# Gate and up products: partial sums written back into PSUM, the last two products accumulated on them

## What was changed

M5 is copied out of bank d by ACT (`keep_m5`), as M1 is. U3 = M7 + U2 is written back into bank c. The quadrant U3 + M5 goes to SBUF as `CG[up]`, with M5 read from the copy. U2 + M5 is written by DVE into bank b. m4 is now accumulated on U3 in bank c and m3 on U2 + M5 in bank b, so that these banks then hold finished quadrants: silu and the multiplication read them there, and the two later additions of DVE are gone. The waits are changed with it: m4 waits for the quadrant U3 + M5 to have been formed, since it was read from bank c, and m3 for the write to bank b.

```diff
 # DVE
-            e.tensor_add(U3[:, :], bank(ffn_bank(u, "c")), U2[:, :]).then_inc(v_u3, 1)
-            e.wait_ge(t_m5, u + 1)
+            c = bank(ffn_bank(u, "c"))
+            e.tensor_add(c, c, U2[:, :]).then_inc(v_u3, 1)
+            e.wait_ge(s_m5, u + 1)
             e.wait_ge(v_u3, u + 1)
-            c22, c21, c12 = (U3, U3, U3) if up else CG
-            e.tensor_add(c22[:, :], bank(ffn_bank(u, "d")), U3[:, :]).then_inc(v_c22, 1)
+            if u >= 2:
+                e.wait_ge(v_fuse, 4 * ((u + 1) // 2) - 4 * up)
+            e.tensor_add(CG[up][:, :], c, M5C[up][:, :]).then_inc(v_c22, 1)
+            e.tensor_add(bank(ffn_bank(u, "b")), U2[:, :], M5C[up][:, :]).then_inc(v_ub, 1)
...
             if u < 47:
                 fourth_sum(u + 1)
-            e.wait_ge(t_m4, u + 1)
             if up:
-                e.wait_ge(v_fuse, 4 * p + 1)
-            e.tensor_add(c21[:, :], bank(ffn_bank(u, "c")), U2[:, :]).then_inc(v_c21, 1)
-            if up:
-                e.wait_ge(v_c21, u + 1)
-                fuse(p, 1, 0, c21[:, :], 3)
-            e.wait_ge(t_m3, u + 1)
-            if up:
-                e.wait_ge(v_fuse, 4 * p + 3)
-            e.tensor_add(c12[:, :], bank(ffn_bank(u, "d")), U2[:, :]).then_inc(v_c12, 1)
-            if up:
-                e.wait_ge(v_c12, u + 1)
-                fuse(p, 0, 1, c12[:, :], 4)
+                e.wait_ge(t_m4, u + 1)
+                fuse(p, 1, 0, bank(ffn_bank(u, "c")), 3)
+                e.wait_ge(t_m3, u + 1)
+                fuse(p, 0, 1, bank(ffn_bank(u, "b")), 4)
 # ACT
+        def keep_m5(u):
+
+            e.wait_ge(t_m5, u + 1)
+            if u >= 2:
+                e.wait_ge(v_ub, u - 1)
+            e.activation(M5C[u % 2][:, :], bank(ffn_bank(u, "d")), AFT.Identity).then_inc(s_m5, 1)
...
             if u >= 2:
                 keep_m1(u)
+            keep_m5(u)
...
-                e.wait_ge(v_c21, u + 1)
-                silu(p, 1, 0, CG[1][:, :])
-                e.wait_ge(v_c12, u + 1)
-                silu(p, 0, 1, CG[2][:, :])
+                e.wait_ge(t_m4, u + 1)
+                silu(p, 1, 0, bank(ffn_bank(u, "c")))
+                e.wait_ge(t_m3, u + 1)
+                silu(p, 0, 1, bank(ffn_bank(u, "b")))
 # PE (m6, m7 and m5 also wait for the new readers of their banks, one unit back)
         def m4(u):
-            e.wait_ge(v_u3, u + 1)
+            e.wait_ge(v_c22, u + 1)
             product(u, "c", a_raw(u, 1, 1), ts(T4), False).then_inc(t_m4, 1)
 
         def m3(u):
             e.wait_ge(v_s4, u + 1)
-            e.wait_ge(v_c22, u + 1)
-            product(u, "d", s_sum(u, 4), x2(1, 1), False).then_inc(t_m3, 1)
+            e.wait_ge(v_ub, u + 1)
+            product(u, "b", s_sum(u, 4), x2(1, 1), False).then_inc(t_m3, 1)
```

More of the change, by code:

```diff
@@ L247, in build_nc @@
     U2 = at("U2", 512, F32, o_wv + 4096)
-    U3 = at("U3", 512, F32, o_wv + 6144)
-    CG = [at(f"CG{i}", 512, F32, o_bc + 2048 * i) for i in range(3)]
+    M5C = [at("M5Ca", 512, F32, o_wv + 6144), at("M5Cb", 512, F32, o_bc + 2048)]
+    CG = [at("CG0", 512, F32, o_bc), at("CG1", 512, F32, o_bc + 4096)]
     FUSE = at("FUSE", 49152, BF16, o_ot)
@@ L354, in build_nc @@
     v_c22 = sem("v_c22")
-    v_c21 = sem("v_c21")
-    v_c12 = sem("v_c12")
+    v_ub = sem("v_ub")
     v_fuse = sem("v_fuse")
@@ L360, in build_nc @@
     s_m1 = sem("s_m1")
+    s_m5 = sem("s_m5")
     v_out = sem("v_out")
@@ L1006, in vector_prog @@
             if u > 0:
-                e.wait_ge(v_c12, u)
+                e.wait_ge(v_ub, u)
             e.wait_ge(t_m6, u + 1)
@@ L1013, in vector_prog @@
             e.wait_ge(v_u2, u + 1)
-            if up == 0 and p > 0:
-                e.wait_ge(v_fuse, 4 * p)
-            e.tensor_add(U3[:, :], bank(ffn_bank(u, "c")), U2[:, :]).then_inc(v_u3, 1)
-            e.wait_ge(t_m5, u + 1)
+            c = bank(ffn_bank(u, "c"))
+            e.tensor_add(c, c, U2[:, :]).then_inc(v_u3, 1)
+            e.wait_ge(s_m5, u + 1)
             e.wait_ge(v_u3, u + 1)
-            c22, c21, c12 = (U3, U3, U3) if up else CG
-            e.tensor_add(c22[:, :], bank(ffn_bank(u, "d")), U3[:, :]).then_inc(v_c22, 1)
+            if u >= 2:
+                e.wait_ge(v_fuse, 4 * ((u + 1) // 2) - 4 * up)
+            e.tensor_add(CG[up][:, :], c, M5C[up][:, :]).then_inc(v_c22, 1)
+            e.tensor_add(bank(ffn_bank(u, "b")), U2[:, :], M5C[up][:, :]).then_inc(v_ub, 1)
             if up:
                 e.wait_ge(v_c22, u + 1)
-                fuse(p, 1, 1, c22[:, :], 1)
+                fuse(p, 1, 1, CG[1][:, :], 1)
                 e.wait_ge(t_m2, u + 1)
@@ L1511, in m6 @@
             if u >= 2:
-                e.wait_ge(v_u2, u - 1)
+                e.wait_ge(v_fuse if u % 2 else s_silu, 4 * (u // 2))
             product(u, "b", s_sum(u, 2), ts(T2), True).then_inc(t_m6, 1)
@@ L1517, in m7 @@
             if u >= 2:
-                e.wait_ge(v_c21, u - 1)
+                e.wait_ge(v_fuse if u % 2 else s_silu, 4 * (u // 2) - 1)
             product(u, "c", s_sum(u, 3), x2(0, 1), True).then_inc(t_m7, 1)
@@ L1523, in m5 @@
             if u >= 2:
-                e.wait_ge(v_c12, u - 1)
+                e.wait_ge(s_m5, u - 1)
             product(u, "d", s_sum(u, 1), ts(T1), True).then_inc(t_m5, 1)
         def m4(u):
-            e.wait_ge(v_u3, u + 1)
+            e.wait_ge(v_c22, u + 1)
             product(u, "c", a_raw(u, 1, 1), ts(T4), False).then_inc(t_m4, 1)
```

## The computation

```python
x = x + attention(layernorm(x))     # x: (4, 2048, 2048); 16 heads, latent K and V, RoPE, causal
x = x + ffn(layernorm(x))

def qmm(x, w, scale):               # w rounded to float8_e4m3fn
    return (x @ fp8(w)) * scale

def ffn(x):                         # 2048 -> 6144 -> 2048
    gate = silu(qmm(x, gate_w, gate_scale))
    up = qmm(x, up_w, up_scale)
    return qmm(gate * up, down_w, down_scale)
```

## Baseline

| | |
|---|---|
| median of 3 runs | 1524.52 us (1524.07 to 1528.32) |
| profiled execution: its time, its span | 1523.84 us, 1522.3 us |
| PE busy over the span | 97% |
| DVE, ACT, POOL busy over the span | 53%, 26%, 20% |
| PE, DVE, ACT busy in 1050 to 1100 us (inside the gate and up stage) | 50.00, 36.64, 9.20 us of 50 |

### Profiler output for the unedited kernel

How to read it: one execution, slowest core, us unless ns; L and a number is a source line. 1 busy time by engine, 2 the same in 40 slices (tenths; PEclk the granted TensorE clock), 3 DMA queues, 4 the chain that set the end, 5 groups by cost and what they waited for, 6 DMA issues and landing times.

```text
span 1522.3 us, 23721 instructions; the slowest of 8 cores (1518.2 to 1522.3 us)
## 1 busy us (share of the span) xinstructions
PE 1477.5 (97%) x8330; PEld 722.4 (47%) x8330; DVE 801.3 (53%) x1344; ACT 394.5 (26%) x528; POOL 305.1 (20%) x270
## 2 busy tenths in 40 slices
PE   3999999999999999999999999999999999999999
PEld 2644555555555444344444444444444444444444
DVE  5835444444455677776767767676776111211111
ACT  3763665666665000211111121111111000000000
POOL 1110010000010100444444444444443100000000
PEclk8999999999999999899999999999999999999999
DMA  9962465221272884644444444444444999349110
GB/s 273 296 123 58 81 90 87 44 46 33 45 122 76 202 202 126 56 48 45 45 43 42 43 45 48 47 43 42 43 43 48 110 106 121 114 60 124 52 56 28
DMA packets 75762, 127.66 MB, mean 84 GB/s; under 512 B 46144, under 2 KB 48768, under 8 KB 70912
## 3 DMA queue, kind: packets, MB, share of 16 engines
q0 software_dynamic: 17856, 58.73, 36.4%
q1 hardware_dynamic: 57792, 67.42, 15.2%
HBM read 233.08 MB, written 16.78 MB: 164 GB/s over the span
## 4 chain that ended last, share of the span: by engine, by line
PE 94%; DMA 2%; DVE 2%; issue 1%; ACT 0%; POOL 0%; SPq 0%; DVEq 0%; ACTq 0%; POOLq 0%
PE PS L1489 38%; PE PS L1568 22%; PE PS L1296 7%; PE PS L1482 7%; PE PS L1375 4%; PE PS L1351 4%; PE PS L1305 4%; PE PS L1315 4%; PE PS L1260 3%; DMA WST<-wkva 1%; PE PS L1324 1%; DMA X<-xq 1%; PE PS L1338 0%; DVE X2T L987 0%; DVE BNSb L727 0%
## 5 line engine op out<-in xcount | busy, mean ns | idle before, releaser
L1117 ACT ACTIVATE P<-PS,NEGB 128x1024 bf16<-128x1024 f32 x192 | 169.9, 900 | 116.9 <-PE PS L1351 106.6
L1489 PE MATMUL PS<-X2T,W 128*128 128x512 bf16 x768 | 180.9, 379 | 0.0
L1050 DVE TENSOR_TENSOR OB<-PS,DSC 128x512 f32<-128x512 f32 (+2 forms) x33 | 22.3, 676 | 276.4 <-PE PS L1568 215.6
L1568 PE MATMUL PS<-WDa,FUSE 128*128 128x512 fp8e4 (+2 forms) x816 | 166.2, 366 | 0.0
L1568 PEld LDWEIGHTS PS<-WDa,FUSE 128*128 128x128 bf16 x816 | 77.9, 98 | 88.3
L1489 PEld LDWEIGHTS PS<-X2T,W 128*128 128x128 fp8e4 x768 | 75.2, 98 | 90.6
L1296 PE MATMUL PS<-XQT,WQ 128*128 128x512 bf16 x512 | 116.7, 379 | 0.5 <-DVE NEGB L800 0.5
L1482 PE MATMUL PS<-WO,OT 128*128 128x512 bf16 x480 | 103.8, 379 | 0.0
L1197 ACT ACTIVATE SIL<-CG,CF 128x512 bf16<-128x512 f32 x72 | 51.8, 721 | 189.8 <-DVE CG L1020 124.6
L1489 PE MATMUL PS<-X2T,WSa 128*128 128x512 bf16 x384 | 92.4, 384 | 3.6 <-DVE X2T L987 3.6
L1489 PE MATMUL PS<-T,WSa 128*128 128x512 bf16 x384 | 92.3, 384 | 3.5 <-DVE T L926 3.5
(11 more groups left out here) (158 smaller groups left out, 2034.1 us busy)
## 6 DMA issues: line engine op xcount, KB each, us to landing
W<-gu POOLq DMA_DIRECT2D x48, 512.0 KB, 8.8
WQ<-wq POOLq DMA_DIRECT2D x16, 512.0 KB, 6.5
X<-xo SPq DMA_DIRECT2D x8, 1024.0 KB, 8.4
WO<-wo POOLq DMA_DIRECT2D x16, 512.0 KB, 8.1
RES<-xq SPq DMA_DIRECT2D x8, 1024.0 KB, 6.3
res_scr<-RES SPq DMA_DIRECT2D x8, 1024.0 KB, 5.6
RB<-res_scr SPq DMA_DIRECT2D x32, 256.0 KB, 6.1
out<-OB SPq DMA_DIRECT2D x31, 256.0 KB, 2.5
```

Of the source, the lines that this page charges most:

```text
L1117: e.activation(p_ap(gs, off, w), A(PS, (gs % 2) * 1024 + off, [[4096, 128], [512, 2], [1, w]]), AFT.Exp, bias=NEGB[:, h % 2:h % 2 + 1], sc ...
L1489: mm = e.matmul(bank(ffn_bank(u, which)), weights[:, c * 128:(c + 1) * 128], moving(c), start=(first and c == 0), stop=(c == 7), skip_grou ...
L1568: mm = e.matmul(bank(b, lo, hi), FUSE[:, c * 1024 + t * 128:c * 1024 + (t + 1) * 128], wd(db, c, lo, hi), start=(c == 0), stop=(c == 47), ...
```

## Forecast, written ahead of the run

PE was taken to bound the gate and up stage, busy 50.00 of 50 us. m4's stalls of 9 to 14 us plus 2 to 4 in units 0 and 1 gave 1524.5 + 14 = 1538.5 us, range 1529 to 1546.

## Measured

Run time went up by 1.1%.

The changed kernel took 1542.0 us (median of 4 runs, 1539.56 to 1546.41), against 1525.15 for the kernel before: a ratio of 1.011, 95% interval 1.0082 to 1.0139. It is 16.9 us slower; the forecast was 14 us slower, 1538.5, with a range of 1529 to 1546. In some executions the cores of one die had a lower granted clock and took 4% to 16% longer; these stand in none of the medians and ratios here.

What follows compares the result with a forecast made beforehand.

Steps and rivals of the forecast that it cites:

- main term: Gate and up stage, 46 units: m4 waits for m5's end, ACT's copy and DVE's addition, stalling 9 to 14 us in all.
- DVE's saved additions win nothing: Gate and up stage: two DVE additions of 0.69 us leave each unit, one enters; none lies on the path, so no gain.
- m4 starts 0.2 to 0.3 us late in each unit, 9 to 14 us: Gate and up stage: m4's weight load comes 0.29 us too late, some 0.1 perhaps hidden; over 46 units 9 to 14 us.
- hand-over from ACT to DVE: Between ACT's copy of M5 and DVE's addition, in the chain m4 waits for: taken as 0.10 us.
- 0.1 us of a late weight load: At m4: some 0.1 us of lateness may be hidden, since a load takes 0.098 and starts 0.22 us before its matmul.
- Units 0 and 1: 2 to 4 us: m4 directly follows m5 without m2 between; chain shows nearly whole, 0.3 + 1.73 us each, some perhaps hidden behind making T4.
- m3 doesn't stall: Last product of a unit: m3 comes 1.73 us after m4, bank b's write only 0.69 after the quadrant, so no stall.
- The sum: Stalls of all units together: 11 to 18 us, taken as 14 us on top of 1524.5.
- The granted clock: PE's granted clock should stay at 1.00, the gaps being so short.
- The way it might have ended otherwise: Real ends and hand-overs 0.25 us quicker: m2 covers the chain, only the first units' stalls stay; 1527 us, within 0.3%.

## Review

### Why the prediction was right

The main cause of the loss is that the fourth product (m4) now waits for a chain that begins at the end of the fifth (m5): ACT's copy of M5, then DVE's addition that reads the bank on which the fourth product will accumulate. One product of 1.73 us (m2) stands in between, and the chain is 0.26 us longer than it hides. With a second product moved in between, for units 2 to 47, the gate and up stage fell from 606.95 to 594.5 us; with one put there in units 0 and 1 as well, to 591.0, against 590.5 in the kernel before the change. Nothing else of the change costs measurable time: in those runs all of DVE's writes into PSUM and all of ACT's copies were still made. The mechanism was forecast as it came. The size of its main term came out right in part by luck, as told below.

**"DVE's saved additions win nothing."** Right. DVE's busy time in the stage fell from 428.7 to 417.6 us and the kernel became slower; PE, busy 50.00 of 50 us before, had been the bound, and DVE had only to be in time. One addition less in each unit is 48 x 0.69 = 33 us, of which DVE itself kept only 11: the sum written into bank b took 1.18 us and not 0.69 in nearly every unit.

**"m4 starts 0.2 to 0.3 us late in each unit, 9 to 14 us."** Right in the sum: 0.26 us in each, 46 x 0.26 = 12 us, and 12.45 us came back when the chain was hidden. But two terms were off, in opposite directions. The hand-over from ACT to DVE was put at 0.10 us, which was read off one the other way, from DVE to ACT; it took 0.24 (copy ended at 1004.24, addition began at 1004.48). And 0.1 us of a late weight load was to be hidden; 0.18 was: the load went out 1.79 us behind m5's end instead of 1.35, 0.44 late, and m4 only 0.26, because the first load came 0.03 us ahead of its matmul and not 0.22. How much of the range was luck, a run shows: with the hand-over brought down to the 0.10 us of the forecast, by putting DVE's wait for the copy last, m4 was 0.13 us late and the stage 9.45 us longer than before the change, less than the 11 us at the low end of the forecast sum.

**Where the 0.14 us more came from.** Ahead of the addition DVE had three waits in the program, and the one for the copy stood first. Once it was met, the sequencer still stepped through the other two, long met, at about 0.07 us each. The chain that ended last shows it, here in unit 33 of the changed kernel (lines 1016, 1017 and 1019 are the three waits):

```profile
1028.61 0.61 ACT M5Cb L1192
1029.22 0.03 issue
1029.24 0.02 DVEq L1016
1029.27 0.05 issue
1029.31 0.02 DVEq L1017
1029.34 0.05 issue
1029.38 0.02 DVEq L1019
1029.40 0.04 issue
1029.45 0.70 DVE CG L1020
```

With the wait for the copy last, the hand-over was 0.10 us, m4 was 0.13 us late, and the stage 599.95 us: 7.0 of the 16.35 us hung on the order of these waits.

**"Units 0 and 1: 2 to 4 us."** Right: 3.5 to 3.7. The chain showed there as two waits of 1.7 us; against the kernel before, m4 of unit 0 started 1.80 us late and m4 of unit 1 another 1.87, where the forecast had up to 2.03 for each. Nothing of it was hidden behind the making of T4, DVE's sum that m4 of unit 0 also needs: it ended at 618.28, and m5 only at 622.36.

**"m3 doesn't stall."** Right: the last product, which waits for DVE's write into bank b, came 1.73 us behind m4, in its turn, though the write took 1.18 us and not 0.69: it ended at 1006.26, and m3's weights went out at 1006.82.

**The sum.** 12 + 3.7 = 15.7 of the 16.35 us, against 14 forecast. Most of the other 0.7 are two units, the same two in all eight cores. In unit 33 ACT began its copy 0.27 us later than its turn (1028.61 and not 1028.34). In unit 14 the copy was in time, and DVE began its addition 0.59 us behind the copy's end and not 0.24; the 0.35 us passed between the second and the third of the three waits. Why in these two units stays open.

**The granted clock** was forecast to stay at 1.00 in such short gaps, and it did: 1.00 from 700 to 1200 us in the changed kernel, as in the kernel before.

**The way it might have ended otherwise**, m2 hiding the whole chain, would have needed the real hand-overs to be 0.25 us quicker; they were 0.14 slower.

### What to carry to other kernels

When work moves from another engine into an accumulation on PE, what is saved on that engine is worth nothing while PE is the bound; what counts is the chain from the last product that it needs to the next one that needs it, against the products that stand between. Sum it link by link, with a hand-over measured at a place with as many waits, and put the wait that is met last at the end of the list. If it is some tenths too long, one independent product moved into it hides it whole: here that gave 12.45 us in the stage, and the shorter hand-over 7.0. Even with the chain hidden everywhere the kernel took what it had taken before the change (1528.3 us against 1528.69 in the same set): the work saved on DVE won nothing.

### What the runs showed of the hardware

- A wait that is already met costs time on DVE's sequencer when it stands behind the one that is met last: 0.07 us each. With two such waits moved ahead of the last one, ACT to DVE took 0.10 us and not 0.24, and a unit 12.21 us on PE and not 12.35.
- A product started less late than its first weight load: the load went out 0.44 us late and the matmul started 0.26 us late. Otherwise the first load goes out 0.22 us ahead of its matmul, after this wait 0.03.
- DVE's sum of two SBUF tensors into PSUM took 0.69 us in the last units, where GpSimd had no work, and 1.18 in most others, ending 0.55 us after GpSimd's addition (1005.71 to 1006.26). In all 46 units where that addition was running, on every core, it ended 0.55 to 0.57 us behind it, however long it had then taken (0.83 to 1.47 us in the slowest core). In the tile view of the changed kernel:

```profile
L1021 DVE TENSOR_TENSOR PS<-U,M5Ca x24: 690/1180/1473, 623.8 to 1190.6; 128x512 f32<-128x512 f32 x24
L1015 DVE TENSOR_TENSOR PS<-PS,U x48: 699/700/700, 620.1 to 1199.8; 128x512 f32<-128x512 f32 x48
```

The addition with one operand in PSUM (line 1015) never slowed, in all 48 units, and writing its result into the bank that it reads cost 0.70 against 0.69 us into SBUF. The Trainium skill, "SBUF — State Buffer", section "Who interferes with whom", has the rule: a DVE instruction with two SBUF inputs contends with a GpSimd instruction that reads SBUF. The trace agrees, with 1.18 against 0.69 us.
